# Top layers evaluated for pairs of 128-row tiles, lookups moved behind the fourth octet, and a reordered set-up, in an interaction network for 2,048 rows

### What is the reference?

```python
e = stack([tbl_f[ids[:, f]] for f in range(26)], axis=1)        # 2048 x 26 x 32, fp32
x1 = einsum('bik,bjk,hij->bhk', e, e, W1) + b1                  # 128 outputs
x2 = einsum('bik,bjk,hij->bhk', x1, e, W2) + b2                 # 128 outputs
z = concatenate([x1, x2], axis=1).sum(-1)                       # 2048 x 256
h = maximum(concatenate([z, dense_ctx], axis=1) @ W_top1 + b_top1, 0)   # 272 -> 512
h = maximum(h @ W_top2 + b_top2, 0)                             # 512 -> 256
y = h @ W_top3                                                  # 256 -> 1
```

### Which lines change?

The top layers work on 256 columns (two tiles) at a time: the first layer of the pair before in even tiles, the second layer, the weighted sum and the last matmul in odd tiles. The lookup for the next tile stands behind the fourth octet, right in front of `z_sums`. Tile 1 does no top layers; the last two tiles are done one by one at the end. In the set-up, the ids of tile 0 are loaded apart from the rest, the permutation sums of GpSimd go to VectorE, GpSimd goes on to the gathers of tile 1 at once, the one-hot columns of tile 1 get a buffer of their own and are formed early, and the lookup of tile 1 stands ahead of tile 0's octets. The lookup ids are laid out so that a tile's are contiguous.

```diff
-        one_hot = early_w[0:LR, 0:LCH * P // 2].bitcast(BF16).rearrange("p (c b) -> p c b", b=P)
+        one_hot = sb("one_hot", [LR, LCH, P], BF16)
-        V1_BANKS = 7
+        V1_BANKS = 6
...
         @block.gpsimd
             gather(0, 0, every=True)
-            v1_complete(pool)
-            pool.wait_ge(s_add, 1)
-            sum_weights(pool, PARTS_POOL, 0).then_inc(s_addp, 1)
-            pool.wait_ge(s_addp, 1)
-            sum_weights(pool, PARTS_POOL, 1).then_inc(s_addp, 1)
+            pool.wait_ge(s_idsrest, 16)
             for t in range(1, TILES):
                 gather(t, t % 2)
...
         @block.tensor
+            def top1(e, done, cols, dense, chunks):
+                width = cols.stop - cols.start
+                if chunks[0] == 0:
+                    pe.wait_ge(s_yc, e + FREE)
+                    pe.wait_ge(s_zc, 2 * done + FREE)
+                for c in chunks:
+                    n = slice(c * P, (c + 1) * P)
+                    h = bank[:, TOP_BANK[c % 2], 0:width]
+                    if c >= 2:
+                        pe.wait_ge(s_h1c, M1 * e + c - 1)
+                    pe.matmul(h, wt1_sb[:, 0, n], z_sb[:, 0, cols], start=True, stop=False)
+                    pe.matmul(h, wt1_sb[:, 1, n], z_sb[:, 1, cols], start=False, stop=False)
+                    pe.matmul(h, wt1d_parts[:, n], dense_parts[:, dense], start=False, stop=True).then_inc(s_h1, 1)
...
-            def tile(g, u, first=False, last=False):
-                t = 2 * g + u
-                rows0_sums(g, u, t, (0,))
-                rows1_sums(g, u, t, (0,))
-                top1(t - 1, 1 - u, (0, 1), first)
-                rows0_sums(g, u, t, (1,))
-                rows1_sums(g, u, t, (1,))
-                top1(t - 1, 1 - u, (2, 3))
-                rows0_sums(g, u, t, (2,))
-                rows1_sums(g, u, t, (2,))
-                top2(t - 1, 1 - u)
-                if not last:
-                    lookup(t + 1)
-                rows0_sums(g, u, t, (3,))
-                rows1_sums(g, u, t, (3,))
-                top3(t - 1, 1 - u)
-                z_sums(t, u)
+            def even_tile(g):
+                t = 2 * g
+                octet(g, 0, t, 0)
+                top1(g - 1, t, BOTH, bass.ds(BLK * (g - 1), BLK), (0, 1))
+                octet(g, 0, t, 1)
+                top1(g - 1, t, BOTH, bass.ds(BLK * (g - 1), BLK), (2, 3))
+                octet(g, 0, t, 2)
+                octet(g, 0, t, 3)
+                lookup(t + 1, (s_h1c, M1 * g))
+                z_sums(t, 0)
+            def odd_tile(g):
+                t = 2 * g + 1
+                octet(g, 1, t, 0)
+                top2(g - 1, BOTH, (0,))
+                octet(g, 1, t, 1)
+                top2(g - 1, BOTH, (1,))
+                octet(g, 1, t, 2)
+                octet(g, 1, t, 3)
+                lookup(t + 1, (s_h2c, M2 * g))
+                top3(g - 1, BOTH)
+                z_sums(t, 1)
+            def last_tile():
+                g, t, e = BLOCKS - 1, TILES - 1, BLOCKS - 1
+                before = (e, TILES - 1, COLS[0], slice(P * (TILES - 2), P * (TILES - 1)))
+                octet(g, 1, t, 0)
+                top2(g - 1, BOTH, (0, 1))
+                octet(g, 1, t, 1)
+                octet(g, 1, t, 2)
+                top3(g - 1, BOTH)
+                octet(g, 1, t, 3)
+                top1(*before, range(M1))
+                top2(e, COLS[0], range(M2))
+                z_sums(t, 1)
+                top3(e, COLS[0])
+                top1(e + 1, TILES, COLS[1], slice(P * t, P * TILES), range(M1))
+                top2(e + 1, COLS[1], range(M2))
+                top3(e + 1, COLS[1])
+            pe.wait_ge(s_cast, 6)
+            lookup(1, first=True)
             for o in range(OCT):
                 rows0_sums(0, 0, 0, (o,))
                 rows1_sums(0, 0, 0, (o,))
-            pe.wait_ge(s_cast, 6)
-            lookup(1, first=True)
             weight_transposes()
...
         @block.scalar
-            act.dma_start(idx_all[:], ids.rearrange("(t p) f -> p t f", p=P)).then_inc(s_ids, 16)
+            act.dma_start(idx_all[:, 0], tile_ids[:, 0]).then_inc(s_ids, 16)
+            act.dma_start(w1s[:, V1W - 1:V1W], b1).then_inc(s_b1load, 16)
+            act.dma_start(idx_all[:, 1:TILES], tile_ids[:, 1:TILES]).then_inc(s_idsrest, 16)
...
         @block.vector
             def tile_operands(g, u, first=False):
                 group_operands(g, u, 0)
-                if not first:
-                    weight_h2(2 * g + u - 2, u)
+                if u == 0 and not first:
+                    weight_h2(g - 2, BOTH)
                 group_operands(g, u, 1)
                 group_operands(g, u, 2)
...
-            for n in range(PARTS - 1):
-                less_part(n)
+            less_part(0)
+            dve.wait_ge(s_rows, 1)
+            lookup_columns(0, 1, first=True)
+            less_part(1)
             group_operands(0, 0, 0)
             group_operands(0, 0, 1)
             set_ones(1)
             v1_complete(dve)
-            dve.wait_ge(s_add, 1)
-            EARLY = 8
+            EARLY = 4
             sum_runs(PARTS_DVE[:EARLY], 0)
             group_operands(0, 0, 2, first=True)
+            sum_weights(dve, PARTS_XY, 0)
             sum_runs(PARTS_DVE[EARLY:], 0).then_inc(s_add, 1)
             dve.wait_ge(s_add, 2)
+            sum_weights(dve, PARTS_XY, 1)
             sum_runs(PARTS_DVE, 1).then_inc(s_add, 1)
```

More of the change, by code:

```diff
@@ L237, in dlrm_program @@
         w1s = sb("w1_sym", [P, V1W])
[L240 to L243, removed]
-        one_hot = early_w[0:LR, 0:LCH * P // 2].bitcast(BF16).rearrange("p (c b) -> p c b", b=P)
+        w1_sb = GS[:].rearrange("p x b -> p (x b)")[:, 0:F * F].rearrange("p (m l) -> p m l", l=F)
+        w2_sb = T[:, 0:F, 0:P]
+        one_hot = sb("one_hot", [LR, LCH, P], BF16)
         scale_sb = sb("scale", [P, NS])
@@ L276, in dlrm_program @@
         s_ids = sem("ids_loaded")
+        s_idsrest = sem("ids_after_tile0_loaded")
         s_w1load = sem("w1_loaded")
+        s_b1load = sem("b1_loaded")
         s_w2load = [sem(f"w2_loaded{n}") for n in range(len(W2_PARTS))]
@@ L293, in dlrm_program @@
         s_add = sem("weight_sums_step")
-        s_addp = sem("weight_sums_gpsimd_step")
         s_vt = sem("weights_transposed")
@@ L331, in dlrm_program @@
         COLS = (slice(0, P), slice(P, BLK))
+        BOTH = slice(0, BLK)
+        EVALS = BLOCKS - 1 + 2
         def pairs(t, j0, j1, l0, l1, m0, m1):
@@ L401, in dlrm_program @@
         HALF_XY = (X + Y) // 2
-        PARTS_POOL = [(S_XYC - h * XH, -h * XYR, h * XH, (h + 1) * XH, seg) for h in range(2) for seg in SEG_XY]
-        PARTS_POOL += [(S_1 + 1 - 2 * XH, -SPARE, 2 * XH, X, (0, X, HALF_XY, Y, F)),
+        PARTS_XY = [(S_XYC - h * XH, -h * XYR, h * XH, (h + 1) * XH, seg) for h in range(2) for seg in SEG_XY]
+        PARTS_XY += [(S_1 + 1 - 2 * XH, -SPARE, 2 * XH, X, (0, X, HALF_XY, Y, F)),
                        (S_1 + 1 + SPARED - 2 * XH, SPLIT - SPARE, 2 * XH, X, (SPLIT, HALF_XY, Y, Y, F))]
@@ L435, in load_lookup_ids @@
             def load_lookup_ids(t, u):
-                sp.dma_start(ids_sb[u][:], ids_lookup[:, bass.ds(P * t, P)].unsqueeze(0).broadcast_to([P, NL, P])
+                sp.dma_start(ids_sb[u][:], ids_lookup[bass.ds(t, 1)].broadcast_to([P, NL, P])
                              ).then_inc(s_lids[u], 16)
@@ L465, in _ @@
             y_tiles = out.rearrange("(t b) o -> t o b", b=P)
+            y_pairs = out.rearrange("(g b) o -> g o b", b=BLK)
             def spread_gram(t, u):
@@ L477, in spread_gram, with store @@
                     sp.dma_start(T[r:r + NF, S_G, COLS[u]], GS[XYR:R0, j, :]).then_inc(s_gab, 16)
-            def store(t, u):
-                sp.wait_ge(s_yc, t + 1)
-                sp.dma_start(y_tiles[t], y_sb[:, COLS[u]]).then_inc(s_out, 16)
+            def store(e, dst, cols):
+                sp.wait_ge(s_yc, e + 1 + FREE)
+                sp.dma_start(dst, y_sb[:, cols]).then_inc(s_out, 16)
             def next_lookup_ids(t, u):
@@ L485, in next_lookup_ids, with tile @@
                 load_lookup_ids(t, u)
-            def tile(g, u, ids=True):
+            def tile(g, u, ids=True, first=False):
                 t = 2 * g + u
@@ L491, in tile @@
                     next_lookup_ids(t + 3, 1 - u)
-                store(t - 1, 1 - u)
+                if u and not first:
+                    store(g - 1, y_pairs[g - 1], BOTH)
             spread_gram(0, 0)
             next_lookup_ids(3, 1)
-            tile(0, 1)
+            tile(0, 1, first=True)
             with sp.Fori(1, BLOCKS - 2) as g:
@@ L502, in _ @@
                 tile(t // 2, t % 2, ids=False)
-            store(TILES - 1, 1)
-            sp.wait_ge(s_out, 16 * (TILES + FREE))
+            for u in range(2):
+                store(BLOCKS - 1 + u, y_tiles[TILES - 2 + u], COLS[u])
+            sp.wait_ge(s_out, 16 * (EVALS + FREE))
         @block.gpsimd
@@ L533, in _ @@
                 pe.sem_inc(s_p1[u], FREE)
```

(167 more changed lines are left out.)

4 lines of the change are left out of this document (removed).

### Where does the old version spend its time?

One profiled execution on the slowest core, in us unless ns is written; L12 is line 12 of the kernel. 1 busy time (PEld: TensorE's weight loads), 2 busy tenths in 40 slices (PEclk: granted clock), 3 DMA queues, 4 the chain that ended last, 5 costly groups with the idle time before them and its releaser, 6 DMA issues.

```text
span 502.0 us, 11894 instructions
## 1 busy us (share of the span) xinstructions
PE 449.6 (90%) x4604; PEld 429.3 (86%) x4604; DVE 332.4 (66%) x488; ACT 318.7 (63%) x849; POOL 326.3 (65%) x338
## 2 busy tenths in 40 slices
PE   1960979399999999999999999999999999999996
PEld 0420978399999999999999999999999999999995
DVE  4539980949687786959494949494949586776100
ACT  3594348366667675757585757676676666675752
POOL 3778877777777777777777777777676767600000
PEclk9995599789999999999999999999999999999999
DMA  7571015111215121213171211312112211100000
GB/s 209 108 150 27 9 21 41 14 14 29 40 24 43 23 44 19 46 18 44 18 36 26 35 29 30 34 32 33 27 36 27 37 24 39 18 1 8 1 9 1
DMA packets 33863, 17.86 MB, mean 36 GB/s; under 512 B 11473, under 2 KB 33199, under 8 KB 33711
## 3 DMA queue, kind: packets, MB, share of 16 engines
q1 hardware_dynamic: 21198, 11.97, 15.1%
q0 software_dynamic: 10432, 5.36, 7.0%
q10 hardware_dynamic: 2208, 0.21, 0.4%
HBM read 15.71 MB, written 0.01 MB: 31 GB/s over the span
## 4 chain that ended last, share of the span: by engine, by line
PE 78%; POOL 11%; DMA 4%; issue 4%; ACT 2%; DVE 1%; POOLq 0%; ACTq 0%
PE bank L584 22%; PE bank L617 22%; PE bank L570 14%; POOL embedding_sb L515 10%; PE bank L598 7%; PE bank L642 6%; PE bank L632 3%; PE bank L633 3%; DMA embedding_sb<-tbl,idx_all_sb 2%; ACT sums_sb L749 2%; DMA idx_all_sb<-ids 1%; PE bank L634 1%; DVE shared_sb L905 1%; POOL sums_sb L356 1%; POOL sums_sb L360 0%
## 5 line engine op out<-in xcount | busy, mean ns | idle before, releaser
L515 POOL DMA_INDIRECT embedding_sb<-tbl,idx_all_sb x326 | 321.0, 985 | 110.2 <-issue 97.7
L617 PEld LDWEIGHTS bank<-sums_sb,shared_sb 128*128 128x128 f32 x1024 | 115.5, 192 | 10.0 <-issue 10.0
L617 PE MATMUL bank<-sums_sb,shared_sb 128*128 128x128 f32 x1024 | 118.1, 276 | 6.0 <-ACT sums_sb L749 6.0
L858 DVE TENSOR_TENSOR early_weights_sb<-lookup_ids_sb,bank 125x2048 bf16<-125x2048 int32 (+1 forms) x30 | 115.2, 3879 | 0.0
L749 ACT ACTIVATE sums_sb<-bank 128x432 f32<-128x432 f32 x128 | 67.9, 530 | 60.6 <-PE bank L584 60.1
L917 DVE TENSOR_SCALAR top_activations_sb<-top_activations_sb,w_top_sb 128x128 f32<-128x128 f32 x16 | 5.2, 326 | 127.3 <-ACT top_activations_sb L782 127.3
L584 PE MATMUL bank<-blockdiag_sb,products_sb 128*128 128x108 f32 x512 | 67.9, 288 | 0.0
L584 PE MATMUL bank<-blockdiag_sb,shared_sb 128*128 128x108 f32 x512 | 66.2, 284 | 0.0
L731 ACT ACTIVATE gram_sb<-bank 16x320 f32<-16x320 f32 x64 | 27.4, 428 | 59.5 <-PE bank L570 57.5
L584 PEld LDWEIGHTS bank<-blockdiag_sb,products_sb 128*128 128x128 f32 x512 | 63.1, 201 | 0.0
L584 PEld LDWEIGHTS bank<-blockdiag_sb,shared_sb 128*128 128x128 f32 x512 | 61.4, 196 | 0.0
(11 more groups left out here) (63 smaller groups left out, 504.1 us busy)
## 6 DMA issues: line engine op xcount, KB each, us to landing
lookup_ids_sb<-ids_lookup SPq DMA_DIRECT2D x15, 384.0 KB
embedding_sb<-tbl,idx_all_sb POOLq DMA_INDIRECT x326
early_weights_sb<-w2t SPq DMA_DIRECT2D x1, 1152.0 KB, 7.5
w_top_sb<-w_top_in SPq DMA_DIRECT2D x2, 512.0 KB
sums_sb<-gram_sb SPq DMA_DIRECT2D x64, 16.0 KB
blockdiag_sb<-tbl SPq DMA_DIRECT2D x4, 156.2 KB
sums_sb<-gram_sb SPq DMA_DIRECT2D x32, 8.0 KB
early_weights_sb<-w2t SPq DMA_DIRECT2D x1, 384.0 KB, 5.0
```

Of the source, the lines that this page charges most:

```text
L515: pool.indirect_dma_start(out=E[u][:, f * K:(f + 1) * K], out_offset=None, in_=tables[f], in_offset=bass.IndirectOffsetOnAxis(ap=idx_all[: ...
L617: mm = pe.matmul(z, V[rows, s, :], T[rows, s, COLS[u]], start=n in (0, Z2_SLABS), stop=n in (Z2_SLABS - 1, NS - 1))
L858: dve.tensor_tensor(one_hot[:, c:c + m * n, :].rearrange("p (f c) b -> p f c b", f=m), ids_sb[u][0:LR, i:i + m, :].unsqueeze(2).broadcast_ ...
```

### How long did it take before?

| what | value |
|---|---|
| time, median of 3 | 501.28 us |
| profiled execution, time and span | 503.81 us, 502.0 us |
| TensorE busy | 449.6 us (90% of the span) |
| VectorE, ScalarE, GpSimd busy | 332.4, 318.7, 326.3 us |
| chain that ended last, by engine | PE 78%, POOL 11%, DMA 4%, issue 4%, ACT 2%, DVE 1% |
| granted clock over the span | 0.963 of full speed |

### Did it help?

New time over old: 0.9603, so faster.

The kernel after takes 480.98 us (median of 4 runs, 480.32 to 482.11) against 501.38 us before: ratio 0.9603, 95% interval 0.9576 to 0.9630. The prediction's 487 us lay 6 us too high.

A forecast was written before the change was run, and what follows sets the result against it. The prediction took TensorE to set the period from tile 1 on. From 501.3 us it took 10.9 for the tiles and 4.5 for the set-up, giving 485.9; with a little for the gathers, 487 us, range 480 to 494.

The forecast's parts named there:

- The tiles: TensorE from tile 1 on: 11.5 us saved over tiles 2 to 14, 4.8 in tile 1, 5.4 lost at the end; net 10.9.
- 1.8 us for a pair of tiles: Saving per pair on TensorE: 0.2 us second layer, 0.6 first, 0.2 last, 0.8 from two stops; 0.9 us a tile.
- The cost of a matmul of 256 columns: Wide top layers on TensorE: 128 columns take 0.113 us, 453 take 0.38, so 256 should take about 0.215 us.
- the second layer: Top layers on TensorE: same columns in half the instructions, estimated to save 0.2 us a pair of tiles.
- The first layer: Top layers on TensorE: same columns in half the instructions, estimated to save 0.6 us a pair of tiles.
- The first and the last tile: Tile 1 loses its top work, 4.8 us; the last tile takes it back and waits for ScalarE between layers, 5.4.
- The set-up: Before tile 1: GpSimd starts tile 1's gathers 5 to 8 us earlier, but VectorE's longer sums slow them; 4.5 us saved.
- have room before tile 1: Set-up: forming one-hot columns holds up VectorE, but the transposes behind it have slack before tile 1; no cost counted.
- The slowdown that was feared: Tiles: gathers at 24.9 us a tile, little below the new period of 25.4, may eat part of it early on.
- the little that the forecast had added for them: Allowance for gathers in the tiles, which took the sum from 485.9 to 487 us.

### Why was the prediction right in direction and low in size?

The kernel went from 501.38 to 480.98 us, ratio 0.9603; forecast were 487 us and a range of 480 to 494, so the time lies at the low edge. The largest part of the gain is the tile order on TensorE, 11.9 us measured alone; the contiguous layout of the lookup ids adds 5.3 us and the reordered set-up 2.7 us (running ratios 0.9763, 0.9657 and 0.9603 of 501 us; each step is known to about 2 us).

*The tiles: 10.9 us forecast, 11.9 us measured.* The new tile order alone, in the kernel before, took 488.39 us, ratio 0.9763. The forecast had 1.8 us for a pair of tiles; the trace shows 1.72 (50.91 us against 52.63). Moving the lookup behind the fourth octet, alone, removed the stop of 0.40 us in front of `z_sums` (the 64 matmuls that end a tile) in all tiles but the last, which has no lookup, and was worth 6.9 us; pairing is worth the other 5.0. The cost of a matmul of 256 columns, worked out from one of 453 as 0.215 us, came out at 0.219. So the second layer gained 0.1 us a pair (3.60 to 3.50 us), not 0.2: its columns stay, and columns are nearly all it costs. The first layer gained 0.4 (4.32 to 3.94 us), not 0.6. That the sum still came out is in part luck: the octets, cut up by other work less often, gained 0.3 us a pair (23.94 to 23.63 us) that the forecast had not counted.

*The first and the last tile: 4.8 us less and 5.4 us more forecast.* The trace shows 6.28 less and 5.1 more. Nearly all of tile 1's extra 1.5 us comes from the clock. Before, TensorE stood 8.23 us in front of tile 1 and started its first octet at a granted clock of 0.50, the lower level of 1.2 GHz; the octet took 5.65 us against 2.95 later. After, it stood 2.24 us, the clock fell to 0.50 within the octet, and it took 4.45. With the work right behind the octet the loss was 3.0 us before and 1.7 after. The stand alone does not decide it: two other kernels stood 2.22 us at the same place, and their first octets ran at 1.00.

*The set-up: 4.5 us forecast, 8.0 measured (5.3 + 2.7). This is the term that failed.* The forecast let tile 1's gathers start 5 to 8 us sooner and took off a part of that, because gathers slow down beside VectorE's sums. The new layout of the lookup ids, which is part of the change, had no term in it. The issue did move by 8.4 us (75.40 to 67.03), and one gather did take 7.46 us there. But the landing, 11.8 us behind the issue, was taken as given. It was not: a load of 384 KB of lookup ids in pieces of 512 bytes ran at the same time, while the DMA engines moved 34 to 39 GB/s in all. From 74 to 82 us the load's queue moved 515 packets and the gathers' queue 32, one gather's worth of the seven that were issued. The change lays the ids of a tile out in one piece, and the same load is over in 4 us, with the gathers moving beside it. That layout alone, with nothing else of the change, took the kernel before to 493.31 us, ratio 0.9853, more than the forecast gave the whole set-up; VectorE's wait for these gathers fell from 14.08 to 4.73 us, and in two more kernels with the strided load they came as late (waits of 12.36 and 13.73 us). The Trainium skill ("DMA: Bandwidth & Descriptors", section "Issuing engines are not separate DMA queues") says that DMAs of SyncE and GpSimd run on the same 16 engines and interleave; the trace agrees that the two share the engines, but under the strided load they hardly interleave, with 515 packets to 32.

The savings of the set-up are partly substitutes, which a sum of separate terms can't show. The layout is worth 7.4 us in the kernel before, 5.3 with the new tile order there already, and 3.1 when it is taken out of the kernel after; the first and the last of these differ by more than the noise. Taking tile 1's one-hot columns and lookup back behind the weight sums, in the kernel after, cost 4.5 us, which within the noise is all that the whole reordering is worth (2.7): the forecast had given forming these columns early no price, as the transposes behind them "have room before tile 1". While the gathers were late, there was such room; with the layout alone changed, the chain that starts tile 1 already ran through the one-hot columns (7.62 us) and the lookup, and TensorE stood 5.89 us for them. In the kernel after, what starts tile 1 is ScalarE, 8.38 us of weight copies and 5.58 us of fills of the block-diagonal operand.

*The slowdown that was feared did not come.* Gathers at 24.9 us a tile were to eat part of the shorter period. VectorE does wait for gathers in the kernel after (43.2 us in 8 waits before the transposes into one buffer), but TensorE shows no wait on operands between tile 1 and the tail, so the little that the forecast had added for them, from 485.9 to 487 us, was not needed.

*What stays open:* how the 2.7 us of the reordering divide between the early ids of tile 0, the sums moved to VectorE and the early one-hot columns; the first two were not tried alone, and the third only by taking it back. Why pieces of 512 bytes, read by 128 partitions, move so slowly, and why they hold back the other queue, was not tried either.

### What carries over to other kernels?

When an engine waits for a transfer, split the wait into issue and landing, and look at what each DMA queue moves in between: an early issue helps only the first part, and here two lines of data layout were worth 5.3 us, the rearranging of the set-up on four engines 2.7. Where an engine must wait for another's result (here TensorE for the copies out of PSUM before `z_sums`), independent work of its own belongs in between; moving the lookup there brought 6.9 us, at least as much as halving the instruction count of three layers (5.0 us). Parts of a set-up that end at nearly the same time are not worth their separate savings; measure each with the others in place.

### What did the runs show of the hardware that was not expected?

The same 384 KB took some 14 us in pieces of 512 bytes (issued at 72.12 us, DMA share back to 0.09 behind 86 us) and 3.6 us in pieces of 3 KB (median to landing). Gathers of 128 rows of 128 bytes landed in 2.4 us in the median of the kernel after, while one under the strided load took 11.8. Two queues need not share the DMA engines evenly: under the strided load the gathers' queue moved 13 to 32 packets in 8 us, in three kernels, and the load's 515 to 649; beside the contiguous load the gathers moved 108 packets in 4 us.

A gather instruction of GpSimd, 0.94 us otherwise, took up to 7.46 us while VectorE added pairs of operands from SBUF. The Trainium skill ("GPSIMD Engine Reference", section 8, "Key points") names VectorE instructions with two SBUF inputs among those that contend with GpSimd; the trace agrees, as gathers beside VectorE's one-hot columns, which read one input from PSUM, kept to 0.94 or 0.95 us. The size of it varies: beside a tile's products of two SBUF operands, gathers took 0.94 to 1.43 us.
